# Reordering the first down product, moving a normalisation to ScalarE and re-placing search steps in a two-layer feed-forward kernel

### What does this kernel compute?

```python
def attn(x, w_gate, w_up, w_down):          # x: 2048 x 1024, weights 2752 x 1024 and 1024 x 2752
    s = silu(x @ w_gate.T)
    k = int(0.5 * 2752)
    _, idx = top_k(-abs(s), k)              # the k smallest magnitudes of each row
    s[rows, idx] = 0
    return (s * (x @ w_up.T)) @ w_down.T

def ffn(x, q, scale, zero):                 # gate, up and down dequantised
    h = silu(x @ Wg.T) * (x @ Wu.T)
    return h @ Wd.T

x = x + layernorm(attn(layernorm(x)))
out = x + layernorm(ffn(layernorm(x)))
```

### What does the change do?

Five things, each on one core and with the same arithmetic.

- The first down product goes through chunks 0 and 1 for all four tiles, then through chunks 2 and 3 for tiles 0 and 1, then through chunks 2 and 3 for tiles 2 and 3. The transposes of the normalised tiles 0 and 1 follow the products (2, 2) and (2, 3).
- In the first pass ScalarE normalises the rows of x (it had been VectorE), and the split of the second chunk goes in halves.
- GpSimd multiplies the up stage tile by tile as each is evacuated, not four tiles at once.
- Steps of the first two searches in the up chunks: three of four tiles for the first pair (it had been two of three), the second pair from tile 58 on (it had been 60); the masks come at 45, 49 and 105, 109.
- In the batches some steps move: one from the first down product to the gate blocks, three from the last two up blocks to the second down product.

```diff
-UP_FREE = [k for k in range(3, 128) if k % 3 != 2]
-UP_STEPS = (UP_FREE[:NBITS], [k for k in UP_FREE if k >= 60][:NBITS])
-UP_MASKS = ((49, 52), (107, 111))
+UP_STEPS = ([k for k in range(3, 64) if k % 4 != 2][:NBITS], [k for k in range(58, 128) if k % 3 != 2][:NBITS])
+UP_MASKS = ((45, 49), (105, 109))
...
-DOWN_A_STEPS = ((1, 1, 1, 2), (2, 2, 2, 1), (2, 2, 2, 1), (0, 0, 0, 0))
-GATE_STEPS = (0, 1, 2, 2, 2, 2, 2, 1) + (0,) * 14
-UP_STEPS_B = (0,) * 11 + (1, 2, 1) + (2,) * 8
-DOWN_B_STEPS = ((2, 2, 2, 1), (2, 2, 0, 0), (0, 0, 0, 0), (0, 0, 0, 0))
+DOWN_A_STEPS = ((1, 1, 1, 2), (2, 2, 2, 1), (2, 2, 1, 1), (0, 0, 0, 0))
+GATE_STEPS = (0, 2, 2, 2, 2, 2, 2, 1) + (0,) * 14
+UP_STEPS_B = (0,) * 11 + (1, 2, 1) + (2,) * 6 + (1, 0)
+DOWN_B_STEPS = ((2, 2, 2, 2), (2, 2, 2, 0), (0, 0, 0, 0), (0, 0, 0, 0))
...
+DOWN_A = [(c, t) for c in range(2) for t in range(BT)] + \
+    [(c, t) for half in range(2) for c in (2, 3) for t in (2 * half, 2 * half + 1)]
...
             for k in range(4 * NCH):
-                pool.wait_ge(bank_free[BT - 1], 4 * NCH + k + 1)
                 pool.wait_ge(stage_full[k % 2], 16 * (k // 2 + 1))
-                nc.gpsimd.tensor_tensor(stage[k % 2], stage[k % 2], s_stage[k % 2], ALU.mult).then_inc(su_done, 1)
+                for u in range(BT):
+                    pool.wait_ge(bank_free[u], 4 * NCH + k + 1)
+                    rows = stage[k % 2][:, u, :]
+                    last = nc.gpsimd.tensor_tensor(rows, rows, s_stage[k % 2][:, u, :], ALU.mult)
...
+            def x_norm(t):
+                u, x = t % BT, x_slot[t % 8]
+                act.wait_ge(norm_ready, t + 1)
+                nc.scalar.activation(x, x, ACT.Identity, scale=rx[:, u:u + 1], bias=nb[:, u:u + 1]).then_inc(xs_ready, 1)
...
             for t in range(NT):
+                if t + 3 < NT:
+                    x_norm(t + 3)
                 if t + 2 < NT:
                     x_high(t + 2)
                 evacuate(t // BT, t % BT)
                 if t == 4:
                     chunk_magnitude(1)
                 if t == 8:
-                    chunk_high(1)
+                    chunk_high(1, first_half)
+                if t == 9:
+                    chunk_high(1, second_half)
...
+                for c, t in DOWN_A:
...
+                    if c == 2 and t >= 2:
+                        x1_high(t - 2)
+                    j = counts(0, j, DOWN_A_STEPS[c][t])
...
-            def x_back(t):
-                u, x = t % BT, x_slot[t % 8]
+            def x_scale(t):
+                u = t % BT
                 dve.wait_ge(rstd_ready, t + 1)
                 then(nc.vector.tensor_scalar(rx[:, u:u + 1], rs[:, u:u + 1], XS, None, ALU.mult))
-                nc.vector.tensor_scalar(x, x, mv[:, u, 0:1], rx[:, u:u + 1], ALU.subtract, ALU.mult)\
-                    .then_inc(xs_ready, 1)
+                nc.vector.tensor_scalar(nb[:, u:u + 1], mv[:, u, 0:1], rx[:, u:u + 1], -1.0, ALU.mult, ALU.mult)\
+                    .then_inc(norm_ready, 1)
...
             for t in range(2, NT):
-                x_back(t)
-                if t + 1 < NT:
-                    x_front(t + 1)
-                if t == 7:
+                if t + 2 < NT:
+                    x_front(t + 2)
+                x_low(t)
+                if t + 2 < NT:
+                    x_scale(t + 2)
+                if t == 6:
                     chunk_scales(1)
-                x_low(t)
                 if t == 10:
-                    chunk_low(1)
+                    chunk_low(1, 0)
+                if t == 11:
+                    chunk_low(1, 1)
...
+                for c, t in DOWN_A[:10]:
...
+                    j = steps(0, j, DOWN_A_STEPS[c][t])
                 x1(0)
                 x1(1)
-                x1_low(0)
+                for t in range(2):
+                    x1_low(t)
+                    j = steps(0, j, DOWN_A_STEPS[2][2 + t])
                 x1(2)
-                x1_low(1)
                 x1(3)
                 x1_low(2)
                 x1_low(3)
```

More of the change, by code:

```diff
@@ L160, in build @@
         rx = sb("rstd_scaled", [P, BT], FP32)
+        nb = sb("mean_scaled", [P, BT], FP32)
         half = sb("minus_half", [P, 1], FP32)
@@ L251, in build @@
         var_ready, rstd_ready = sem("var_ready"), sem("rstd_ready")
-        xs_ready = sem("xs_ready")
+        norm_ready, xs_ready = sem("norm_ready"), sem("xs_ready")
         tp_done, hi_done, lo_done = sems("tp_done", 2), sems("hi_done", 2), sems("lo_done", 2)
@@ L259, in build @@
         stored = sems("stored", 2)
-        stage_full, su_done = sems("stage_full", 2), sem("su_done")
+        stage_full, su_done, su_parts = sems("stage_full", 2), sem("su_done"), sem("su_parts")
         s_full = sems("s_full", 2)
@@ L277, in halved @@
         def halved(j):
-            return j + 2
+            return 2 * j + 2 if j < 2 else j + 3
         def group(b, g):
@@ L523, in _ @@
             for k in range(4 * NCH):
-                pool.wait_ge(bank_free[BT - 1], 4 * NCH + k + 1)
                 pool.wait_ge(stage_full[k % 2], 16 * (k // 2 + 1))
-                nc.gpsimd.tensor_tensor(stage[k % 2], stage[k % 2], s_stage[k % 2], ALU.mult).then_inc(su_done, 1)
+                for u in range(BT):
+                    pool.wait_ge(bank_free[u], 4 * NCH + k + 1)
+                    rows = stage[k % 2][:, u, :]
+                    last = nc.gpsimd.tensor_tensor(rows, rows, s_stage[k % 2][:, u, :], ALU.mult)
+                    if u < BT - 1:
+                        last.then_inc(su_parts, 1)
+                last.then_inc(su_done, 1)
+                pool.wait_ge(su_parts, (BT - 1) * (k + 1))
                 pool.wait_ge(su_done, k + 1)
@@ L568, in down_magnitude, with chunk_high @@
                                      accum_out=mxd[:, m:m + 1]).then_inc(wd_mag, 1)
-            def chunk_high(j):
+            def x_norm(t):
+                u, x = t % BT, x_slot[t % 8]
+                act.wait_ge(norm_ready, t + 1)
+                nc.scalar.activation(x, x, ACT.Identity, scale=rx[:, u:u + 1], bias=nb[:, u:u + 1]).then_inc(xs_ready, 1)
+            def chunk_high(j, cols=slice(0, KB * CW)):
                 act.wait_ge(scales_ready, j + 1)
-                for cols in (first_half, second_half) if j == 0 else (slice(0, KB * CW),):
-                    nc.scalar.activation(wa[chunk_place(j)][:, 0, cols], raw(0, KB * CW)[:, cols], ACT.Copy,
-                                         scale=mul[:, j:j + 1]).then_inc(split_hi, 1)
+                nc.scalar.activation(wa[chunk_place(j)][:, 0, cols], raw(0, KB * CW)[:, cols], ACT.Copy,
+                                     scale=mul[:, j:j + 1]).then_inc(split_hi, 1)
             def unit_high(n):
@@ L621, in _ @@
             chunk_magnitude(0)
+            x_norm(0)
+            chunk_high(0, first_half)
             x_high(0)
-            chunk_high(0)
+            chunk_high(0, second_half)
+            x_norm(1)
             x_high(1)
+            x_norm(2)
             for t in range(NT):
+                if t + 3 < NT:
+                    x_norm(t + 3)
                 if t + 2 < NT:
@@ L710, in _ @@
                 j = 0
[L711 to L721, removed]
+                for c, t in DOWN_A:
+                    if c == 0 and b:
+                        act.wait_ge(out_stored[t], 16 * b)
+                    y_rows(0, c, t, inv_a[:, t, c:c + 1])
+                    if c == 0 and t < 3:
+                        for t2, part in h_parts(t):
+                            h_high(b, t2, part)
+                    if c == 2 and t >= 2:
+                        x1_high(t - 2)
+                    j = counts(0, j, DOWN_A_STEPS[c][t])
                 x1_high(2)
@@ L801, in x_front, with chunk_low @@
                 mean_var(x_slot[t % 8], t % BT)
-            def x_back(t):
-                u, x = t % BT, x_slot[t % 8]
+            def x_scale(t):
+                u = t % BT
                 dve.wait_ge(rstd_ready, t + 1)
                 then(nc.vector.tensor_scalar(rx[:, u:u + 1], rs[:, u:u + 1], XS, None, ALU.mult))
-                nc.vector.tensor_scalar(x, x, mv[:, u, 0:1], rx[:, u:u + 1], ALU.subtract, ALU.mult)\
-                    .then_inc(xs_ready, 1)
+                nc.vector.tensor_scalar(nb[:, u:u + 1], mv[:, u, 0:1], rx[:, u:u + 1], -1.0, ALU.mult, ALU.mult)\
+                    .then_inc(norm_ready, 1)
             def x_low(t):
                 low(t, xT_a[:, t, 1, :, :], xT_a[:, t, 0, :, :], KB)
-            def chunk_low(j):
+            def chunk_low(j, half=None):
+                cols = slice(0, KB * CW) if half is None else (first_half, second_half)[half]
                 place = wa[chunk_place(j)]
[L815 to L819, removed]
+                dve.wait_ge(split_hi, halved(j) - 1 if half == 0 else halved(j))
+                nc.vector.scalar_tensor_tensor(out=place[:, 1, cols], in0=raw(0, KB * CW)[:, cols],
+                                               scalar=mul[:, j:j + 1], in1=place[:, 0, cols], op0=ALU.mult,
```

(45 more changed lines are left out.)

### What did one profiled run look like?

One profiled execution on the slowest core, in us unless ns is written; L12 is line 12 of the kernel. 1 busy time (PEld: TensorE's weight loads), 2 busy tenths in 40 slices (PEclk: granted clock), 3 DMA queues, 4 the chain that ended last, 5 costly groups with the idle time before them and its releaser, 6 DMA issues.

```text
span 2943.9 us, 45318 instructions
## 1 busy us (share of the span) xinstructions
PE 2842.5 (97%) x19848; PEld 1967.4 (67%) x19848; DVE 2031.8 (69%) x2766; ACT 1263.9 (43%) x1289; POOL 218.1 (7%) x201
## 2 busy tenths in 40 slices
PE   7999999899889999999999999999999999999998
PEld 5666666566556786446898544899744589854477
DVE  7668777789779685888788598878589884221102
ACT  4333434785674462456354436626244642011100
POOL 1000000223223100000000000000000000000000
PEclk9999999999999999999999999999999999999999
DMA  5566776645545534332343333243424224223232
GB/s 205 157 239 235 255 249 224 244 163 194 186 153 212 198 114 166 131 119 104 155 158 136 152 129 120 98 175 129 192 86 153 108 111 173 83 101 115 86 118 97
DMA packets 83110, 458.04 MB, mean 156 GB/s; under 512 B 6880, under 2 KB 29664, under 8 KB 57056
## 3 DMA queue, kind: packets, MB, share of 16 engines
q1 hardware_dynamic: 66016, 393.27, 36.8%
q0 software_dynamic: 16896, 61.87, 5.5%
HBM read 347.11 MB, written 108.00 MB: 155 GB/s over the span
## 4 chain that ended last, share of the span: by engine, by line
PE 80%; DVE 9%; DMA 5%; ACT 3%; issue 2%; POOL 1%; SPq 0%; ACTq 0%; DVEq 0%; POOLq 0%
PE psum L1170 77%; DMA wgu_dram<-weights 2%; PE psum L1160 2%; DVE search_rows L933 1%; ACT y_rows L605 1%; DMA su_dram<-y_rows 1%; DMA search_rows<-s_dram 1%; DMA rows<-in_wg_a 1%; DVE weights L817 1%; DVE junk L933 1%; DVE rows L870 1%; DVE rows L886 1%; DVE rows L871 1%; DVE weights L878 0%; DVE rows L878 0%
## 5 line engine op out<-in xcount | busy, mean ns | idle before, releaser
L1170 PE MATMUL psum<-weights,transposed 128*128 128x256 f16 (+2 forms) x14592 | 1850.9, 290 | 27.4 <-ACT y_rows L599 19.9
L1170 PEld LDWEIGHTS psum<-weights,transposed 128*128 128x128 f16 (+1 forms) x14592 | 1435.8, 99 | 430.7 <-ACT y_rows L599 21.3
L1170 PE MATMUL psum<-transposed,weights 128*128 128x512 f16 (+1 forms) x4608 | 922.1, 364 | 23.3 <-DVE transposed L794 13.7
L1170 PEld LDWEIGHTS psum<-transposed,weights 128*128 128x128 f16 x4608 | 454.0, 99 | 489.2 <-issue 24.6
L605 ACT ACTIVATE junk<-search_rows,candidates 128x2752 uint8<-128x2752 f32 x192 | 496.0, 2583 | 242.5 <-DVE candidates L943 205.1
L933 DVE TENSOR_SCALAR_CACHE_REDUCE junk<-search_rows,candidates 128x2752 uint8<-128x2752 f32 x186 | 572.3, 3077 | 4.5
L1084 DVE SCALAR_TENSOR_TENSOR y_rows<-psum,hb_scales,y_rows 128x512 f32<-128x512 f32 x88 | 66.0, 750 | 310.1 <-PE psum L1170 310.0
L599 ACT ACTIVATE y_rows<-psum,unscales 128x344 f32<-128x344 f32 x256 | 134.9, 541 | 255.4 <-PE psum L1170 248.4
L605 ACT ACTIVATE y_rows<-search_rows,candidates 128x2752 uint8<-128x2752 f32 x64 | 165.4, 2584 | 66.8 <-DVE candidates L943 44.6
L933 DVE TENSOR_SCALAR_CACHE_REDUCE search_rows<-search_rows,candidates 128x2752 uint8<-128x2752 f32 x62 | 190.8, 3077 | 1.8
L702 ACT ACTIVATE y_rows<-psum,unscales 128x512 f32<-128x512 f32 x88 | 59.6, 677 | 299.4 <-PE psum L1170 299.4
(11 more groups left out here) (115 smaller groups left out, 1460.9 us busy)
## 6 DMA issues: line engine op xcount, KB each, us to landing
weights<-wgu_dram SPq DMA_DIRECT2D x44, 2048.0 KB, 8.0
weights<-wda_dram SPq DMA_DIRECT2D x16, 2816.0 KB, 11.0
weights<-wdb_dram SPq DMA_DIRECT2D x16, 2816.0 KB, 9.5
s_dram<-y_rows POOLq DMA_DIRECT2D x32, 688.0 KB, 7.8
search_rows<-s_dram SPq DMA_DIRECT2D x16, 1376.0 KB, 8.1
weights<-s_dram SPq DMA_DIRECT2D x32, 688.0 KB, 4.9
su_dram<-y_rows POOLq DMA_DIRECT2D x32, 688.0 KB, 7.3
rows<-su_dram SPq DMA_DIRECT2D x16, 1376.0 KB, 11.1
```

The source lines that it names most:

```text
L1170: last = nc.tensor.matmul(PS[:, 4 + bank, at:at + width], lhs(hx, hw, kb, m), rhs(hx, hw, kb, m), start=n == 0, stop=n == 3 * blocks - 1)
```

### How fast was the old version?

| what | before |
|---|---|
| time, median of 3 | 2948.87 us |
| profiled execution, its own time | 2945.67 us |
| its span in the trace | 2943.9 us, mean granted TensorE clock 0.985 |
| TensorE busy (matmuls) | 2842.5 us (97%) |
| VectorE busy | 2031.8 us (69%) |
| ScalarE busy | 1263.9 us (43%) |
| GpSimd busy | 218.1 us (7%) |
| one tile of a down product, 66 matmuls | 7.21 us in the chain |
| load of a chunk of first down weights, 2816 KB | 11.0 us to landing (median of 16) |
| stretch 510 to 871.1 us (most of the up chunks) | TensorE 330.42, VectorE 297.62, ScalarE 254.11 us busy of 361.1 |

### What was predicted before the run?

TensorE was taken to bound the kernel, busy 2842.5 of 2943.9 us, with gains only from its 101 us of waiting and slow matmuls after waits. The terms summed to -38 us, giving 2911 us, range 2893 to 2930.

### Faster or slower?

The kernel now needs 1.3% less time.

The changed kernel takes 2906.17 us (median of 4 runs, 2904.96 to 2909.36), against 2947.08 us for the kernel before in runs beside it. The ratio is 0.9869, with a 95% interval of 0.9856 to 0.9881: about 41 us less of run time in the medians. The time lies within the forecast range, 5 us under the forecast 2911.

A forecast was written before the change was run, and what follows sets the result against it.

The forecast's parts named there:

- Ending the first down product by pairs of tiles: Four batches, gate product: first two tiles freed two products of 7.21 us earlier each, removing TensorE's 3.4 us waits: -13.7 us.
- 2 us for slow matmuls behind the waits: Later batches, gate product: the 48 matmuls behind the wait took 7.95 instead of 5.40 us; counted at -2 us.
- Search steps taken out of the last up blocks: Start of the second down product: fewer steps in the last two blocks remove TensorE's wait on VectorE: -6.8 us.
- Normalising on ScalarE: First pass: the 4.6 us wait and slower matmuls behind it go, less about 1 us for a longer start: -5 us.
- The up pass: Up pass: masks four tiles sooner shorten the 12.0 us wait for late second-search rows; half counted, as search is denser: -9 us.
- Tile-by-tile multiplication: First down product: a shorter path to the last store of 12.79 us, on which its evacuations wait: -3 us.
- 2 us paid for the fourth weight load and the extra steps: Cost of +2 us: fourth load has 14.4 us instead of four products; three more search steps enter the second down product.

### Why was the prediction right?

The forecast was 2911 us from a sum of -38; measured were 2906.17, about 41 us less. The direction and the place of the main gain were right. The sizes were not: three terms were too small, by some 12 us together, and one had the wrong sign and was off by 13 us the other way. That these offset each other is luck.

The main cause of the measured gain is that TensorE no longer waits inside the four batches. From the fourth tile of the first down product to the end, the span got 32.4 us shorter of 40.0 in all. The largest part of it is the new order of the first down product, which finishes its tiles two by two: with the old order put back alone, the kernel took 2931.28 us, 21.8 more than the changed one, with four waits of 3.41 us ahead of the gate product back and slower matmuls behind each, some 23 us by the profile.

- **Ending the first down product by pairs of tiles, counted at 13.7 us, and 2 us for slow matmuls behind the waits.** The mechanism was right: x1, the normalised rows, of the first two tiles is ready before TensorE asks for it. The second term was mis-sized. Between the profiled executions of before and after, the waits and what stands beside them gave 14.3 us and the slow matmuls 4.2; with the old order put back alone the slow matmuls cost 8.5 us, since all four waits, not two, were followed by a lower clock.
- **Search steps taken out of the last up blocks, counted at 6.8 us** for the waits at the start of the second down product. Right in kind, too small: with the steps put back alone the kernel took 2924.1 us, and each wait of 2.26 us made the stretch 4.1 us longer, 12 us in three batches. I counted the waits and left out the matmuls behind them, although I had counted them for the gate product.
- **Normalising on ScalarE, counted at 5 us.** The start got 1 us longer as forecast (the first product at 19.84, it had been 18.80), and the wait went; the first pass came out 8.6 us shorter. With VectorE normalising again the kernel took 2916.74 us.
- **The up pass, counted at 9 us: this step failed.** It said that the 12.0 us wait comes from rows of the second search that land late, and that the masks of the first search, after which they can be fetched, now come four tiles sooner. The up pass got 4.2 us longer up to its last scale. With the old places of the searches put back alone the kernel was faster, 2898.74 us. The masks came sooner in the table (one by four tiles, one by three), but the fetch of the rows stands in SyncE's program behind a stage that GpSimd has to free. It moved by 2.4 us and not by 10 to 14, and VectorE could start on the rows no sooner than with the old places. And the second search, started two tiles earlier, put a count that waits for those rows ahead of the magnitudes that TensorE's total needs: a 12.0 us wait on evacuations became a 12.09 us wait on magnitudes. With that start alone moved back by two tiles, the kernel took 2901.36 us. I looked at which wait ended last and not at what else stood in the queues before and behind it.
- **Tile-by-tile multiplication, counted at 3 us.** Right for the first down product (3.65 us less over its first tiles). With one instruction for four tiles again the kernel took 2916.42 us, 10.6 more; 5.3 us of that difference lie where the edit acts, 1.6 of them in the up pass.
- **2 us paid for the fourth weight load and the extra steps.** Neither shows among TensorE's waits. The load landed in 10.8 us (median) with 14.4 us to spend.

The parts taken singly add up to 51 us (21.8 + 16.2 + 10.6 + 11.8 - 9.1) and not to 41. Their intervals are several us wide, and stretches that an edit does not touch moved by some us as well, so no interaction of the parts is claimed from this.

### What carries over to other kernels?

Price a wait of TensorE with the matmuls behind it: find the same work elsewhere in the trace at full clock and take the difference; here 2.26 us cost 4.1. Before a step is moved ahead in one engine's table, read what then stands behind it in that engine's program and who waits for that, and check that its input really comes sooner: a load has its own queue with its own order. When several engines share a stretch, one wait that is removed is only worth what the next one in the chain leaves; of 12.09 us here 7.3 were left.

### What did the hardware show that was not expected?

A short wait can be followed by the lower clock and a longer one not. In the kernel before, after 2.26 us of waiting the granted clock was 0.60 over the next 3.3 us, in a mixture of 1.2 and 2.4 GHz; after 3.42 us in the first batch it stayed at 1.00, and after 3.41 us in the third it was 0.50, that is 1.2 GHz, for 4.84 us. With the old order put back, all four waits of 3.41 us were followed by slow matmuls (0.61, 0.52, 0.50 and 0.50). In the changed kernel four equal waits of 2.42 us were followed by 1.00, 1.00, 0.67 and 1.00. The Trainium skill ("TensorE: Matmul & The Clock Gate", Part 1: The HAM clock gate) states that the activity is judged in windows that run free of the kernel, and that the activity gate knows only the two levels; the trace agrees in that equal waits end differently. What one wait costs cannot be read from its length, then. Whether the same wait ends differently from one execution of a kernel to the next is not shown, since each kernel was traced once.

GpSimd's product of one tile takes 0.91 us when it is alone, but two of them took 8.76 us (5.11 and 3.69) where VectorE ran a scan and two-operand instructions. Timeline of GpSimd, then of VectorE, in the changed kernel:

```profile
677.85 0.92 POOL L533 TENSOR_TENSOR y_rows<-y_rows,weights 128x344 f32<-128x344 f32 x1 [1.93 <-ACT y_rows L614]
684.84 8.76 POOL L533 TENSOR_TENSOR y_rows<-y_rows,weights 128x344 f32<-128x344 f32 x2 [6.07 <-ACT y_rows L614]
```

```profile
683.29 5.95 DVE L1004 TENSOR_TENSOR_SCAN search_rows<-search_rows,ties_dropped 128x2752 bf16<-128x2752 bf16 x1
689.28 3.55 DVE L1005 SCALAR_TENSOR_TENSOR junk<-search_rows,candidates 128x2752 uint8<-128x2752 f32 x1
692.76 3.80 DVE L908 SCALAR_TENSOR_TENSOR rows<-rows,scales 128x2816 f16<-128x2816 f32 x1
```

The two products end at 693.60, after the scan and the instruction behind it, and VectorE's own instructions beside them took 3.55 and 3.80 us, where the kernel before shows 3.08 and 3.15 for the same work with GpSimd idle. The Trainium skill ("SBUF — State Buffer", SBUF: two separate sides) states that the two engines share a pair of ports that one of them holds for a whole instruction; the trace agrees, with 8.76 us for what takes 1.8 alone. Over the whole up pass the 128 products of one tile took 181.1 us, where 32 products of four tiles had taken 107.3. It did not decide the time here: with the single instruction for four tiles put back the kernel was slower.
